# Attention loop in steps of two key tiles, with the row maximum taken out of the score banks

### Which function is being tuned?

```python
q = (_ln(x, lnq_s, lnq_b) @ Wq + bq).reshape(Bq, Sq, H, HD).transpose(0, 2, 1, 3)
k = (_ln(x, lnk_s, lnk_b) @ Wk + bk).reshape(Bq, Sq, H, HD).transpose(0, 2, 1, 3)
v = (_ln(x, lnv_s, lnv_b) @ Wv + bv).reshape(Bq, Sq, H, HD).transpose(0, 2, 1, 3)
scores = jnp.einsum('bhqd,bhkd->bhqk', q, k) / SMAX
mask = jnp.triu(jnp.full((Sq, Sq), -999.0, dtype=scores.dtype), k=Sq - 1)
p = jax.nn.softmax(scores + mask, axis=-1)
att = jnp.einsum('bhqk,bhkd->bhqd', p, v).transpose(0, 2, 1, 3).reshape(Bq, Sq, AHD)
h = att @ Wo + bo + x
```

### Which lines change?

An iteration now has eight steps of two key tiles. The scores of both tiles and heads fill banks 0 to 3. Once the exponentials of a tile have been read, the same banks take the rough products of one tile of 128 queries of the next iteration: 512 keys of both heads in banks 0 and 1, the other 512 in banks 2 and 3, or in banks 6 and 7 in steps 3, 4 and 5. VectorE takes the maximum there, and the next step's scores wait for it. PV moves to bank 4, the sums to bank 5, and banks 6 and 7 take Q, K, V, the output projection and the transposed maxima at fixed steps. The high half of Q gets two buffers of its own (`qhs`). Before the first scores of an attention, seven of the eight tiles of maxima are made instead of five and a half. The conversion of expert weights moves from the last iteration to the last three, and its staging has two buffers instead of three. The loop runs over six pairs of iterations instead of seven; the other iterations are written out. The diff, cut to its core:

```diff
-    def pe_iteration(self, e, n, p, b, first, last):
-        for u in range(U):
-            ...
-            for h in range(2):
-                if not (first and u == 0):
-                    e.wait_ge(self.probs, 2 * U * n + 2 * u + h - 1)
-                self.pe_scores(e, b, h, c, kt)
-            uses_now = extras(u, first, last)
-            for use in uses_now:
-                if use != ("Y", 0):
-                    k = self.pe_extra(e, use, n, p, b, k, chain, first)
-            if u > 0:
-                self.pe_pv(e, n, b, u - 1)
-            ...
+    RING = 6
+    PAIRS_EARLY = KT - 1
+    IN_RING = (3, 4, 5)
+    def pe_iteration(self, e, n, p, b, first=False, last=False, feed=True):
+        for s in range(STEPS):
+            self.pe_scores(e, n, b, s, first)
+            if s == 2:
+                ...
+                e.wait_ge(self.mneg_ready, 2 * n + 2)
+                self.pe_row(e, 1, 7)
+                if not first:
+                    self.pe_y(e, 2 * n - 2, 0, p + b - 1)
+            ...
+            if s == 6 and not last:
+                e.wait_ge(self.max_done, 16 * (n + 1) + 10)
+                if not first:
+                    self.pe_y(e, 2 * n - 1, 1, p + b - 1)
+                e.wait_ge(self.mneg_ready, 2 * (n + 1) + 1)
+                self.pe_row(e, 0, 7)
+            ...
+            if s == 0 and not last:
+                e.wait_ge(self.q_out, 2 * (n + 1) + 2)
+                self.pe_qk(e, 1, p + b, 1 - b, self.RING)
+            if s == 1 and not last:
+                ...
+                e.wait_ge(self.k_out, 2 * (n + 1) + 2)
+                self.pe_v(e, p + b, 1 - b, self.RING)
+            if s == 7 and feed:
+                e.wait_ge(self.mrow_ready, 2 * (n + 1) + 1)
+                ...
+                self.pe_qk(e, 0, p + 1, b, self.RING)
+            if not (first and s == 0):
+                if s == 0 or not last:
+                    self.pe_step_pair(e, n, b, s, first)
+                if s > 0:
+                    self.pe_pv(e, n, b, s - 1)
+                else:
+                    self.pe_pv(e, n - 1, 1 - b, STEPS - 1)
+            if s == 1 and not first:
+                self.pe_sums(e, 2 * n - 1, 1)
+            if s == 5:
+                self.pe_sums(e, 2 * n, 0)
+            ...
+
+    def pe_scores(self, e, n, b, s, first):
+        ...
+                    e.wait_ge(self.probs, 2 * U * n + 2 * u + h - 3)
+                    if paired and j == 0 and h == 0:
+                        e.wait_ge(self.max_done, 2 * pairs - 1)
+                    if paired and j == 1 and beside:
+                        e.wait_ge(self.max_done, 2 * pairs)
+                o = ps[:, 2 * j + h, :]
+        ...
+
+    def pe_pair(self, e, i, b, first_bank, second_bank, probs=None):
+        for k, bank in enumerate((first_bank, second_bank)):
+            if k == 1 and probs is not None:
+                e.wait_ge(self.probs, probs)
+            for h in range(2):
+                r = slice(HD * h, HD * h + HD)
+                last = nc.tensor.matmul(ps[:, bank + h, :], qhs[b][r, P * i:P * i + P], pair[r, KH, 512 * k:512 * k + 512],
+                                        start=True, stop=True)
+            ...
+            last.then_inc(self.halves_full[k], 1)
+
+    def dve_iteration(self, e, n, p, b, first=False, last=False):
+        for s in range(STEPS):
+            if s == 0:
+                    ...
+                    if not last:
+                        self.dve_low(e, 0, n + 1, 1 - b)
+                    self.dve_max(e, n, KT - 1, 0, 2)
+                    self.dve_mneg(e, n, 1)
+            if s == 1 and not last:
+                self.dve_low(e, 1, n + 1, 1 - b)
+                ...
+                self.dve_v(e, p + b, 1 - b, self.RING)
+            if s == 2:
+                if not first:
+                    self.dve_normalise(e, 2 * n - 1, 1, (0, 1))
+                self.dve_mrow(e, n, 1, 7)
+                if not first:
+                    self.dve_add_y(e, 2 * n - 2, 0, 1 - b)
+            if s == 3 and not first:
+                self.dve_normalise(e, 2 * n - 1, 1, (2, 3))
+            ...
+            if s == 6:
+                self.dve_normalise(e, 2 * n, 0, (0, 1))
+                if not last:
+                    if not first:
+                        self.dve_add_y(e, 2 * n - 1, 1, 1 - b)
+                    self.dve_mrow(e, n + 1, 0, 7)
+            if s == 7 or (last and s == 6):
+                if not (last and s == 7):
+                    self.dve_normalise(e, 2 * n, 0, (2, 3))
+            if s > 0 and not last:
+                self.dve_max(e, n + 1, s - 1, 0, self.RING if s in self.IN_RING else 2)
+                if s == 4:
+                    self.dve_mneg(e, n + 1, 0)
+            ...
+
+    def dve_max(self, e, m, i, first_bank, second_bank):
+        for k, bank in enumerate((first_bank, second_bank)):
+            e.wait_ge(self.halves_full[k], 8 * m + i + 1)
+            nc.vector.tensor_reduce(mxp[:, i, :, k], ps[:, bank:bank + 2, :], AX.X, ALU.max).then_inc(self.max_done, 1)
-        turn_f2 = Turn("f2", norm_f2, [(1.0, 0.0, None, xs[0])], [5, 6, 5, 7],
+        turn_f2 = Turn("f2", norm_f2, [(1.0, 0.0, None, xs[0])], [7, 7, 7, 7],
```

More of the change, by code:

```diff
@@ L33 @@
 QH, KL, KH, QL = range(4)
[L35 to L95, removed]
+STEPS = U // 2
 def at(n, value):
     return isinstance(n, int) and n == value
-def ring_base(n, first):
-    return PRO if first else n * R1 + (PRO + R0 - R1)
 def build(nc, t, out):
@@ L134, in build @@
         w2l = sb("w2l", [P, NE, HT * D], F16)
-        stage = sb("stage", [P, 3, 2 * HID], F32)
+        stage = sb("stage", [P, 2, 2 * HID], F32)
         fb2s = stage[0:2, 0, :].bitcast(F16)[:, 0:NE * D]
@@ L217, in build @@
             load_sem(name)
-        staged = [sem(f"staged{i}") for i in range(3)]
+        staged = [sem(f"staged{i}") for i in range(2)]
         w_hi = sem("w_hi")
@@ L379, in __init__ @@
                 self.y_init = s("y_init")
[L380 to L383, removed]
+                self.q_full = s("q_full")
+                self.k_full = s("k_full")
+                self.v_full = s("v_full")
+                self.q_out = s("q_out")
+                self.k_out = s("k_out")
+                self.q_lo = s("q_low")
+                self.k_lo = s("k_low")
                 self.v_ready = s("v_ready")
-                self.max_ready = s("max_ready")
+                self.halves_full = [s(f"half{k}_full") for k in range(NC)]
+                self.max_done = s("max_done")
                 self.mtmp_ready = s("mtmp_ready")
                 self.mneg_ready = s("mneg_ready")
+                self.row_full = s("row_full")
                 self.mrow_ready = s("mrow_ready")
@@ L442, in pe @@
                     e.wait_ge(loads["mask"], 16 * B)
[L443 to L449, removed]
+                self.pe_iteration(e, 0, 0, 0, first=True)
@@ new lines, in pe, with pe_prologue @@
+                with e.Fori(0, 6) as j:
+                    self.pe_iteration(e, 2 * j + 1, j, 1)
+                    self.pe_iteration(e, 2 * j + 2, j + 1, 0)
+                self.pe_iteration(e, 13, 6, 1)
+                self.pe_iteration(e, 14, 7, 0, feed=False)
+                self.pe_iteration(e, 15, 7, 1, last=True, feed=False)
+                self.pe_pv(e, 15, 1, STEPS - 1)
+            def pe_prologue(self, e):
+                e.wait_ge(*self.turn.ready(1, 0))
+                e.wait_ge(self.wsplit_lo, 1)
+                self.pe_qk(e, 0, 0, 0, 0)
+                e.wait_ge(*self.turn.ready(1, min(1, self.turn.n - 1)))
+                e.wait_ge(self.wsplit_lo, 2)
+                self.pe_qk(e, 1, 0, 0, 2)
+                e.wait_ge(self.q_out, 2)
+                e.wait_ge(self.k_out, 1)
+                for i in range(self.PAIRS_EARLY):
+                    if i > 0:
+                        e.wait_ge(self.max_done, 2 * i - 1)
+                    if i == 1:
+                        e.wait_ge(self.k_out, 2)
+                    if i >= 2:
+                        e.wait_ge(self.max_done, 2 * i - 2)
+                    if i == 5:
+                        e.wait_ge(self.mrow_ready, 1)
+                    self.pe_pair(e, i, 0, 4, 2 * (i % 2))
+                    if i == 4:
+                        e.wait_ge(self.mneg_ready, 1)
+                        self.pe_row(e, 0, 2)
+                        self.turn.pe(e, 2)
+                        self.turn.pe(e, 3)
+                e.wait_ge(*self.turn.ready(1, self.turn.n - 1))
+                e.wait_ge(self.wsplit_lo, 3)
+                e.wait_ge(self.max_done, 2 * self.PAIRS_EARLY)
+                self.pe_v(e, 0, 0, 4)
@@ L451, in pe_last_sums @@
             def pe_last_sums(self, e):
[L452 removed]
+                self.pe_sums(e, 2 * NIT - 1, 1)
             def pe_last_y(self, e):
[L455 to L485 removed]
@@ new lines, in pe_scores @@
+            def pe_scores(self, e, n, b, s, first):
+                hb = heads[b]
```

(258 more changed lines are left out.)

399 lines of the change are left out of this document (147 added, 252 removed).

### What does the profiler show before the change?

The page is one execution under the profiler, slowest core; times in us unless marked ns, Lnnn a source line. Parts: engine busy times, 40 slices in busy tenths (PEclk is TensorE's granted clock), DMA queues, the critical chain, the costliest instruction groups (busy, mean ns, idle before and its releaser), DMA issues.

```text
span 2113.3 us, 37663 instructions
## 1 busy us (share of the span) xinstructions
PE 1969.1 (93%) x12000; PEld 808.2 (38%) x12000; DVE 1655.9 (78%) x2510; ACT 1017.3 (48%) x1762; POOL 1089.0 (52%) x459
## 2 busy tenths in 40 slices
PE   4899999999999987899988999999999999989999
PEld 1233333333333323566652333333333333246666
DVE  7777777777777789788887777777777777588886
ACT  5445444444554445444463454444444544454445
POOL 0567776777677763000005767776776677820000
PEclk7899999999999999999998999999999999999999
DMA  5111121111111212000011111211111112000000
GB/s 140 31 31 31 40 50 30 30 30 30 30 30 41 49 40 72 1 0 0 0 31 31 31 31 30 44 45 30 30 30 30 30 32 55 3 1 1 0 0 21
DMA packets 32248, 63.87 MB, mean 30 GB/s; under 512 B 6073, under 2 KB 17721, under 8 KB 32195
## 3 DMA queue, kind: packets, MB, share of 16 engines
q1 hardware_dynamic: 32194, 63.19, 12.8%
HBM read 11.66 MB, written 1.05 MB: 6 GB/s over the span
## 4 chain that ended last, share of the span: by engine, by line
PE 73%; DVE 15%; issue 9%; ACT 2%; DMA 0%; DVEq 0%; SPq 0%
PE ps L579 16%; PE ps L566 9%; PE ps L567 8%; DVE mxp L764 7%; PE ps L553 5%; PE ps L1013 4%; PE ps L597 3%; DVE att L787 3%; PE ps L590 3%; PE ps L995 3%; PE ps L1014 3%; PE ps L1015 3%; PE ps L997 3%; PE ps L996 3%; PE ps L1018 2%
## 5 line engine op out<-in xcount | busy, mean ns | idle before, releaser
L827 POOL TENSOR_TENSOR acc<-acc,pt 128x1024 f32<-128x1024 f32 x384 | 929.2, 2420 | 128.5 <-ACT pt L654 105.6
L654 ACT ACTIVATE pt<-ps 128x512 f32<-128x512 f32 x1024 | 558.2, 599 | 737.5 <-PE ps L567 732.3
L764 DVE TENSOR_REDUCE mxp<-ps 128x2 f32<-128x1024 f32 x512 | 611.7, 1218 | 127.0 <-PE ps L553 119.1
L579 PE MATMUL ps<-pt,vb 128*64 128x512 f32 x2048 | 555.9, 621 | 0.0
L566 PE MATMUL ps<-heads 128*128 128x512 f16 x1024 | 399.4, 390 | 8.1 <-ACT pt L654 8.1
L567 PE MATMUL ps<-heads 67*128 67x512 f16 (+1 forms) x1024 | 395.6, 386 | 0.0
L827 POOL TENSOR_TENSOR acc<-pt 128x1024 f32<-128x1024 f32 x64 | 151.9, 2373 | 370.2 <-ACT pt L654 370.2
L1074 ACT ACTIVATE pt<-ps,now_b 128x512 f32<-128x512 f32 x288 | 189.4, 690 | 217.5 <-PE ps L997 217.1
L566 PEld LDWEIGHTS ps<-heads 128*128 128x128 f16 x1024 | 100.5, 98 | 465.8 <-ACT pt L654 287.3
L787 DVE RECIPROCAL att<-ps 128x128 f32<-128x128 f32 x256 | 240.4, 943 | 12.1 <-PE ps L590 12.1
L1013 PE MATMUL ps<-w2h,heads 128*128 (+1 forms) x1152 | 213.6, 223 | 12.1 <-DVE heads L1160 11.8
(11 more groups left out here) (134 smaller groups left out, 2203.5 us busy)
## 6 DMA issues: line engine op xcount, KB each, us to landing
heads<-pair SPq DMA_DIRECT2D x64, 384.0 KB, 4.4
heads<-pair SPq DMA_DIRECT2D x64, 256.0 KB, 4.8
heads<-pair SPq DMA_DIRECT2D x64, 128.0 KB, 4.7
stage<-in_fw SPq DMA_DIRECT2D x16, 256.0 KB, 3.8
heads<-mrow SPq DMA_DIRECT2D x128, 1.0 KB
x<-in_x SPq DMA_DIRECT2D x4, 256.0 KB, 3.1
acc<-in_wa SPq DMA_DIRECT2D x2, 512.0 KB, 6.0
acc<-in_wb SPq DMA_DIRECT2D x2, 512.0 KB, 3.7
```

What stands on the lines that cost most here:

```text
L579: last = nc.tensor.matmul(ps[HD * h:HD * h + HD, 6, :], vb[b][:, kt, HD * h:HD * h + HD], pt[:, u % 4, h, :], start=(kt == 0), stop=(kt == ...
L654: nc.scalar.activation(pt[:, u % 4, h, :], ps[:, 4 + h, :], ACT.Exp, scale=self.scale).then_inc(self.probs, 1)
L764: nc.vector.tensor_reduce(mxp[:, t_, :, half], slot, AX.X, ALU.max).then_inc(self.max_ready, 1)
L827: nc.gpsimd.tensor_tensor(acc[:, c], one, pt[:, u % 4], ALU.add).then_inc(self.summed, 1)
```

### What were the times without the change?

| | |
|---|---|
| Time, median of 3 runs | 2114.62 us (2112.18 to 2117.59) |
| Span of the profiled execution | 2113.3 us |
| TensorE matmuls busy | 1969.1 us, 93% |
| VectorE busy | 1655.9 us, 78% |
| GpSimd busy | 1089.0 us, 52% |
| ScalarE busy | 1017.3 us, 48% |
| Chain that ended last | TensorE 73%, VectorE 15%, issue 9%, ScalarE 2% |

### What happened to the run time?

Change in run time: -2.6%.

The changed kernel takes 2059.99 us (median of 4 runs, 2057.65 to 2060.27) against 2114.39 us for the kernel before (median of 4): the ratio is 0.9737, 95% interval 0.9723 to 0.9751, or 54.4 us less. The forecast was 2105 us, with a range from 2062 to 2150. One execution further down, 2138.47 us of the kernel before with PV in pairs, fell in a slower state of the chip (granted clock 0.962, its other executions 0.973 to 0.980) and is left out of that run's time.

What follows compares the result with a forecast made beforehand. TensorE was taken to bound the steady loop; 3.0 - 1.8 = 1.2 us an iteration, taken as 0.6 us over 32 iterations (19 us), less about 9 us given back, gave 2105 us, range 2062 to 2150.

Steps and rivals of the forecast that it cites:

- The switches: Steady loop, TensorE: halved switches between scores, maxima and PV save two of 0.1 us, some 1.5 us over eight steps.
- The wait behind the ring: Output projection on TensorE: its wait behind maxima in the shared ring, 1.5 us an iteration, goes as its bank is free.
- The wait for maxima in the scores' own banks: Next scores wait for VectorE's maxima in their banks: TensorE stalls 1.5 us in step 3, about 0.3 us in step 7.
- The slack: Between scores: 2.0 us of PV and first scores against two maxima, 2.44 us; VectorE may be late by some 0.8 us.
- The discount: Steady iteration: the net gain of 1.2 us, less small waits, was taken as 0.6 us over 32 iterations, 19 us.
- The ends: Outside the steady loop: longer prologues (three more maxima before the first scores) and shared banks at stage ends return about 9 us.
- The other side: VectorE's lateness carries from step to step in its strict queue, 1.5 us more an iteration: 2145 us; chance of slower 0.36.

### Why was the prediction right in direction and wrong in size?

**The main cause.** The kernel became 54.4 us faster because TensorE changes less often between kinds of matmuls: scores, the products for the maxima, and PV (the multiplication with V). Two key tiles took 2 x 2.31 = 4.62 us before and 4.26 us after in a plain step, with the same matmuls, and a steady iteration 46.7 and 44.5 us. The evidence is an order put back alone: with PV split around the second scores in six of the eight steps, and nothing else changed, the kernel took 2122.6 us, 0.37% above the kernel before (interval 0.24% to 0.49%). An iteration was then 2.2 us longer than in the changed kernel, as long as before: 1.5 us of it are the matmuls' own spacing and 0.7 us are longer waits that come with that order. In the other direction, the kernel before with PV issued for two tiles together, its ring untouched, took 2088.3 us, 26 us less; PV's own spacing fell by 1.2 us an iteration there.

**The switches, mis-sized.** The forecast said that a step saves "two switches of 0.1 us", "some 1.5 us over eight steps". This is the step that failed: the saving was 2.7 us an iteration. All three kinds of run were doubled, so that in a plain step three of six changes fell away where the forecast counted two, and PV saves at both its ends: eight PV matmuls in a run took 1.87 us against 2 x 1.01. By the spacing of the matmuls without waits, PV fell from 16.1 to 14.8 us an iteration, the scores by 0.8 us and the maxima by 0.5 us. All waits for maxima, measured by the same spacing, rose from 2.0 to 2.5 us, and what is left is the measured 2.2 us. The trace before showed the pieces: the first scores behind PV took 0.32 us where the others took 0.22, and four maxima matmuls in a run 0.54 us where two took 0.32 us:

```profile
507.23 0.54 PE ps L553 x4
```

**The wait behind the ring, right.** It was forecast that the projection's wait for maxima (1.5 us) would go. It did: TensorE's idle time ahead of the projection went from 9.9 us in 300 us to none.

**The wait for maxima in the scores' own banks, right.** The forecast put 1.5 us on step 3, behind two reciprocals and the multiply, and 0.3 us on step 7. In attention B the gap from the last PV of step 3 to the next scores was 2.25 us where others were 0.53: a wait of 1.7 us. Behind step 7 it was 0.95 us, a wait of 0.4 us. (The slack that the forecast set against this does not come out as written: PV and the first scores, 2.0 + 1.0 us, less two maxima, 2.44 us, leave 0.6 us and not 0.8.) By the idle time of the profile, all TensorE's waits for maxima were 2.0 us an iteration (13.8 us in 300), against 1.9 us before (11.9 us in 300). With that multiply and one reciprocal moved two steps on, the kernel took 2028.0 us, 32 us less than the changed kernel, so this wait was a real price of the change: some 25 us of the 32 come from the steady iterations.

**The discount, wrong.** From a net 1.2 us an iteration the forecast took off half "less small waits", without a row for it. The runs showed nothing of that size: the net gain was 2.2 us an iteration, and the loops gained 66.5 us (30.3 and 36.2) where 19 us were forecast.

**The ends, right outside the loops.** 9 us were forecast to be given back at the longer prologues and stage ends. Outside the loops the span grew by 11.7 us: 3.6 us ahead of attention A's first exponential (three more maxima of 1.2 us stand there), 6.2 us between the two loops, 1.8 us at the end. Inside attention A's loop more was lost that the forecast did not have: its fifteenth iteration took 52.3 us where a steady one took 44.6. The conversions of expert weights that the change moved there, 2.75 and 2.84 us on VectorE, stand ahead of a maximum for which TensorE waited 3.2 us, and the granted clock then stood at 0.50 (1.2 GHz) for 10.2 us. No run moved them back.

**The other side did not come.** A lateness of VectorE that adds up from step to step would have cost 1.5 us more an iteration. (The 2145 us given for it leaves out part of the forecast's own terms: 2105 + 32 x 1.5 is 2153 us, beyond its range.) VectorE was busy for 81% of the span, and one of its bursts did stall TensorE once an iteration, but behind that wait the chain ran through TensorE alone, from 531.01 to 543.23 us of the trace, more than two steps.

### What carries over to other kernels?

Where TensorE is busy nearly all the time and its work mixes full matmuls with ones that use half the rows or columns, count the changes between them and price each from the chain: the first matmul behind a change against the others. Then group equal ones, and pay with PSUM banks for it. A wait that changes its place can cost as much as before, so compare waits per iteration and not line by line.

### What did the runs show of the hardware?

In this kernel the price of a change hangs on the part of the array that a matmul uses, not on its operands or its precision. Timeline of after (start us, us, engine, line, operation, tiles, rows x columns of the array used), three passages out of the scores:

```profile
502.62 0.38 PE L482 MATMUL ps<-heads 67*128 67x512 f16 x1
...
502.84 0.38 PE L528 MATMUL ps<-xs,wh 128*128 128x512 f16 x1
...
526.56 0.38 PE L482 MATMUL ps<-heads 67*128 67x512 f16 x1
...
526.87 0.61 PE L510 MATMUL ps<-pair,qh 64*128 64x512 f16 x4
...
541.94 0.38 PE L482 MATMUL ps<-heads 67*128 67x512 f16 x1
...
542.16 1.05 PE L569 MATMUL ps<-wo,att 128*128 x8
```

From scores to Q the next start comes after 0.22 us, as within the scores (whose matmuls use 128 and 67 rows in turn), and so it does from scores to the projection in f32 (541.94 to 542.16). From scores to the maxima, which use 64 rows, it comes after 0.31 us. Leaving PV, which uses 64 columns, costs the same: 0.42 us to the sums, of the same shape, and 0.53 us to the scores. So a change of shape costs some 0.09 to 0.10 us each way, and PV's first pair of matmuls adds 0.05 us: the next pair starts 0.48 us behind it, 0.43 us behind the later ones. The Trainium skill, TensorEngine Tiling (Array Packing), Key Properties, says: "Changing tiling mode (not just tile) drains the TensorE". These spacings agree with it, though that a drain is what fills the 0.1 us is not shown by any run here.

The multiply on VectorE took 2.39 us in the changed kernel's loop (mean of 13 from 400 to 700 us), and 1.97 us in the kernel before. But the 1.97 us is a mean of two: there it took 2.80 and 1.25 us in turn, in the changed kernel 2.38 and 2.43 us. Its work is the same; why its time differs was not tried.
